# Blocks of ones ahead of the turn of the maxima, and out of the gates' expansion

## The diff under test

In L1X and L2X, `turn_max` of every unit but the first (which had it before) now issues four matmuls of ones into bank 2 ahead of its wait for the split maxima; since bank 2 is one of the banks that ScalarE reads, a wait for the exponential of the unit before on that bank stands ahead of them. The ten single matmuls of ones between the first group's expansions in L3F are taken out, and seven are put ahead of the turn of the second group's state. L3X is as it was.

```diff
                 def turn_max(j):
                     if j == 0:
+                        pe_hold(2, 4)
+                    elif L != L3X:
+                        pe.wait_ge(k_ex.sem, k_ex[L, j - 1, 0])
                         pe_hold(2, 4)
                     pe.wait_ge(k_m3.sem, k_m3[L, j])
...
                 for n in range(10):
-                    if g == 0:
-                        pe_hold(2, 1)
                     o = free(("spread", g, n))
...
             for g in G:
                 if g == 1:
+                    pe_hold(2, 7)
                     pe.wait_ge(i_taken.sem, i_taken["router", 0])
                 pe_turn_state(pe, L3X, g)
```

## The computation

```python
# cross-attention (masks and biases differ by layer)
q, k, v = split_heads(x @ Wq), split_heads(ctx @ Wk), split_heads(ctx @ Wv)
scores = einsum('bhqd,bhkd->bhqk', q, k) * scale + mask
attn = softmax(scores, axis=-1)
x = layernorm(x + merge(einsum('bhqk,bhkd->bhqd', attn, v)) @ Wo)

# last feed-forward
logits = gelu(xf @ router_w1 + router_b1) @ router_w2 + router_b2
topk_p, topk_i = top_k(softmax(logits), 2)
for _ in range(2):
    ctx = concatenate([integrated, v])
    shared_ctrl = gelu(ctx @ shared_w1 + shared_b1) @ shared_w2 + shared_b2
    ctrl = experts(repeat(ctx, 2), topk_i)   # gelu(ctx @ w1[e] + b1[e]) @ w2[e] + b2[e]
    # x_sh, v_sh from shared_ctrl, x_r, v_r from ctrl: sigmoid and softplus gates
    integrated, v = mix_and_halt(...)
refined = gelu(integrated @ refine_w1 + refine_b1) @ refine_w2 + refine_b2
x = layernorm(x + xf + integration_weight * refined)
```

## The kernel as it stood

| what | value |
|---|---|
| time, median of 3 runs | 5028.52 us (5012.5 to 5030.3) |
| the profiled execution's own time, and its span | 5026.36 us, 5024.7 us |
| TensorE matmuls busy | 4491.3 us (89%), x24652 |
| VectorE, ScalarE, GpSimd busy | 2635.5 us (52%), 1907.5 us (38%), 990.5 us (20%) |
| the ones' matmuls (line 172) | 324.9 us, x1220 |
| granted clock, L1X of the second pass, 1665 to 1675, 1685 to 1695, 1705 to 1715 | 1.00, 0.50, 1.00 |
| granted clock, L2X of the second pass, 1865 to 1915 | 1.00 |
| granted clock, L3F of the second pass, 2325 to 2335, 2335 to 2345, 2345 to 2355 | 1.00, 0.51, 0.98 |
| the same, 2355 to 2365, 2365 to 2375, 2375 to 2385, 2385 to 2395 | 0.88, 0.50, 0.60, 1.00 |

### Its profile

The page is one execution under the profiler, slowest core; times in us unless marked ns, Lnnn a source line. Parts: engine busy times, 40 slices in busy tenths (PEclk is TensorE's granted clock), DMA queues, the critical chain, the costliest instruction groups (busy, mean ns, idle before and its releaser), DMA issues. The chain is left out here.

```text
span 5024.7 us, 66198 instructions
## 1 busy us (share of the span) xinstructions
PE 4491.3 (89%) x24652; PEld 2349.4 (47%) x24652; DVE 2635.5 (52%) x5937; ACT 1907.5 (38%) x3552; POOL 990.5 (20%) x1124
## 2 busy tenths in 40 slices
PE   6898899889789889989979988998897898899899
PEld 4454444643445444464344544446434454444643
DVE  6656343644656534365465553436546665443654
ACT  3243222636324322264632432226463253222646
POOL 2121100322202110033220211003322021100332
PEclk9999999989999899998999989999999998899989
DMA  2000100000100010000010001000001000100000
GB/s 82 1 3 28 60 6 2 1 18 3 56 1 4 28 60 6 2 1 18 5 54 1 4 28 60 6 2 1 18 5 54 1 4 28 60 6 2 1 18 5
DMA packets 20921, 93.24 MB, mean 19 GB/s; under 512 B 5229, under 2 KB 14445, under 8 KB 17797
## 3 DMA queue, kind: packets, MB, share of 16 engines
q1 hardware_dynamic: 20580, 88.80, 4.7%
HBM read 86.70 MB, written 2.10 MB: 18 GB/s over the span
## 5 line engine op out<-in xcount | busy, mean ns | idle before, releaser
L223 POOL TENSOR_SCALAR rstd_e<-mean_var 128x4 f32<-128x4 f32 x120 | 27.5, 229 | 2346.5 <-DVE mean_var L189 2346.0
L2238 DVE TENSOR_TENSOR arena<-ps,arena 128x512 f32<-128x512 f32 x256 | 176.5, 691 | 459.0 <-ACT arena L2188 459.0
L2188 ACT ACTIVATE arena<-ps 128x512 f32<-128x512 f32 x288 | 172.0, 597 | 598.1 <-PE ps L2134 598.1
L1677 ACT ACTIVATE arena<-ps 77x512 f32<-77x512 f32 x384 | 196.4, 591 | 437.8 <-PE ps L1587 437.8
L172 PE MATMUL ps<-ones_bf 128*128 128x512 bf16 x1220 | 324.9, 405 | 10.1 <-DVE arena L359 3.5
L2597 PE MATMUL ps<-w_even,w_odd 128*128 128x512 f32 x640 | 304.4, 620 | 2.8 <-issue 2.8
L2133 PE MATMUL ps<-xT,w_even 128*128 128x512 f32 x576 | 302.4, 607 | 4.2 <-DVE arena L2225 4.2
L2140 PE MATMUL ps<-arena,w_even 128*128 128x512 f32 x576 | 294.9, 594 | 7.0 <-DVE arena L2238 4.7
L2134 PE MATMUL ps<-arena,w_even 128*128 128x512 f32 x512 | 262.3, 594 | 0.0
L785 PE MATMUL ps<-xT,w_even 128*128 128x512 f32 (+1 forms) x544 | 260.4, 601 | 0.4
L1870 PE MATMUL ps<-arena,w_odd 128*128 128x512 f32 x512 | 220.4, 592 | 0.0
(11 more groups left out here) (443 smaller groups left out, 9360.3 us busy)
## 6 DMA issues: line engine op xcount, KB each, us to landing
w_even<-in_w SPq DMA_DIRECT2D x4, 6916.0 KB, 20.1
w_even<-in_w SPq DMA_DIRECT2D x4, 3313.5 KB, 10.8
w_odd<-in_w SPq DMA_DIRECT2D x4, 2824.5 KB, 9.4
w_odd<-in_w SPq DMA_DIRECT2D x4, 2095.0 KB, 8.6
w_odd<-in_w SPq DMA_DIRECT2D x4, 2048.0 KB, 15.1
x_in<-in_x SPq DMA_DIRECT2D x10, 256.0 KB, 3.0
w_odd<-in_w SPq DMA_DIRECT2D x4, 577.0 KB, 3.3
result<-x_tok SPq DMA_DIRECT2D x8, 256.0 KB, 2.3
```

Of the source, the lines that this page charges most:

```text
L1677: nc.scalar.activation(m["PT"][j % 2][:, c, :], bank(2 + c)[0:KC, :], ACT.Exp, scale=scale)\
L2188: nc.scalar.activation(e_sg[i % 2], bank(i % 2), ACT.Silu).then_inc(e_silu.sem, 1)
L2238: j = nc.vector.tensor_tensor(e_h[i % 2], bank(2 + i % 2), e_sg[i % 2], ALU.mult)
```

## On the chip

New time over old: 0.9859, so faster.

The changed kernel takes 4959.41 us (median of 4 runs, 4950.44 to 4964.12), the kernel before 5029.41 us (5012.5 to 5045.67): 70 us less, ratio 0.9859 with a 95% interval of 0.9824 to 0.9894. The profiled execution took 4959.47 us, with a span of 4957.7 us.

What follows compares the result with a forecast made beforehand. TensorE, 89% busy and partly at half clock behind short waits, was taken to set the time where the change acts. Savings of 18, 12 and 16 us gave 46 less 3, discounted by nearly half: 5002 us, range 4978 to 5030.

Steps and rivals of the forecast that it cites:

- About three units of each pass save 1.55 us: First cross-attention: if the clock stays full, units take 7.25 instead of 8.80 us, saving 18 us in four passes.
- The holds fit into the wait: First cross-attention: four matmuls of ones, about 0.85 us at full clock, fit TensorE's 0.96 and 1.42 us waits.
- The second cross-attention keeps its clock, so waits of 0.82 us are harmless and the holds bring nothing there: Second cross-attention: clock stays 1.00 despite 0.82 us waits; holds bring nothing, cost about 0.1 us a unit, 3 us in all.
- The router, 12 us: Last feed-forward: seven holds fill the 2.32 us wait; the router's small products end about 3 us sooner, 12 us in four passes.
- The expansion of the experts' weights, 16 us for its ten holds taken out: Last feed-forward: removing ten holds from the 8.55 us expansion may save 4 us a pass, 16 us in all.
- The discount by nearly half: Whole sum, 46 us less 3, cut by nearly half: a clock drop may only move, masks may come to limit.
- The way to the slower side: First cross-attention: clock falls anyway, holds add 23 us in four passes, ending at 5051 us; chance of slower 0.07.

## Afterwards

### Why the prediction was right about the direction and wrong about the size

The prediction was 5002 us (4978 to 5030), and the time is 4959 us, outside its range: forecast 27 us less, measured 70 us less. It forecast the right mechanism, matmuls of ones (holds, whose result nobody reads) that keep TensorE's clock full, and two terms of its sum had the wrong size. A unit below is one sequence of 128 tokens in a cross-attention.

**The main cause of the outcome.** In the first of the two cross-attentions the clock fell to half in every pass, behind waits of about 1 us ahead of the turn of the maxima. Four matmuls of ones in each wait keep it full: the four passes of this layer went from 282.9 to 245.2 us, and with these holds alone the kernel took 4994.95 against 5025.82 us, 31 us less, the largest part of the 70. The new wait for the exponentials without the ones left the time as it was (ratio 1.0002), so it is the ones' work that does it.

**"About three units of each pass save 1.55 us", 18 us in all: the term that failed.** The prediction took 7.25 us as the length of a unit at full clock. That unit is the one that also projects the second group's queries, and it takes 7.25 us in the kernel after as well. A plain unit at full clock takes 5.62 us, against 8.80 us at half: 3.2 us saved for each unit, twice the stated size, and the layer gave 37.7 us instead of 18. The number of units was right: 37.7 us in four passes is 2.9 units of 3.2 us a pass. The kernel before had the right length too, in its first pass, by the timeline:

```profile
425.38 0.22 PE L1599 MATMUL ps<-ident_bf,arena 128*128 128x128 bf16 x1 [1.42 <-DVE arena L1751]
...
431.06 0.22 PE L1599 MATMUL ps<-ident_bf,arena 128*128 128x128 bf16 x1 [1.01 <-DVE arena L1751]
...
436.67 0.22 PE L1599 MATMUL ps<-ident_bf,arena 128*128 128x128 bf16 x1 [0.94 <-DVE arena L1751]
...
445.05 0.26 PE L1599 MATMUL ps<-ident_bf,arena 128*128 128x128 bf16 x1 [0.21 <-DVE arena L1751]
...
453.85 0.27 PE L1599 MATMUL ps<-ident_bf,arena 128*128 128x128 bf16 x1 [0.21 <-DVE arena L1751]
```

5.68 and 5.61 us at full clock, then 8.38 and 8.80 us.

**The holds fit into the wait: right.** With and without them a unit at full clock takes 5.62 us. In the second cross-attention they fit as well; only the unit that projects the heads got longer, from 7.25 to 7.50 us, 1 us in four passes where 3 us had been allowed.

**The second cross-attention keeps its clock, so waits of 0.82 us are harmless and the holds bring nothing there: not borne out.** Its granted clock before was 0.95, 0.98, 0.97 and 0.86 over the four passes; the prediction read the calmest of them, and from 1865 on, just behind a low stretch (0.66 from 1860 to 1865). With the holds there alone the kernel was 11 us faster (ratio 0.9982, interval 0.9969 to 0.9994). The layer's own sum (303.4 us after, 304.0 before) doesn't show it, because a pass that begins at half clock takes 78.7 us or more with or without the holds, and such passes fall out differently in each execution: two of four in the kernel after, one of four in the kernel before. What the holds do show is a clock of 1.00 in the later units of all passes; how many us that is worth stays open.

**The router, 12 us: right.** In the last feed-forward the seven holds cut the wait ahead of the second group's turn from 2.32 to 0.69 us, the 16 small products behind it from 3.58 to 1.95 us, and the stage by 10.4 us beside the kernel whose last feed-forward lacks only them. In the time, the seven holds alone gave a ratio of 0.9992, too small to tell from nothing.

**The expansion of the experts' weights, 16 us for its ten holds taken out: right, and somewhat low.** Without them it takes 2.89 us instead of 8.55 in the second pass, 5.7 us saved where 4 had been forecast. The forecast took the other group's 4.4 us as the floor, which was at half clock. With this removal alone the kernel took 5004.96 against 5025.82 us (3 to 23 us less by the interval), and the stage gave 22.9 us in four passes. The masks on GpSimd and the gate functions on ScalarE took nothing back that can be seen.

**The discount by nearly half: the second step that failed.** The terms added up to 43 us; 16 us of that (over a third, not half) were taken off for a clock drop that only moves and for masks that come to limit. Neither happened to an extent that matters: everything outside the first cross-attention and the last feed-forward grew by 4 us. Of the 43 us missed, 20 belong to the unit's wrong length, 16 to the discount, and about 5 to the feed-forward.

**The way to the slower side** needed the clock to fall in the first cross-attention in spite of the holds. In the kernel after it is 1.00 in three of four passes and 0.95 in the first, where the plain units still take 5.62 us.

### What to carry to other kernels

When a short loop of units loses its clock, compare units of like content at either clock before pricing the loss; a unit with an extra projection hides half of it, and one pass of four may be a poor sample. Dummy matmuls that fit into a wait cost nothing there (5.62 us a unit with and without them) and saved 3.2 us for each unit that had run at half clock. They have to go on to the end of the loop: with them in three of its seven units the clock still fell behind the last, for one to three units, and the kernel gained 10 us in place of 31. Where TensorE has no wait to fill, as in the expansion, they are pure cost: ten of them made 2.89 us into 8.55, part of it at half clock.

### What the hardware showed that had not been expected

In the first cross-attention the clock fell behind waits of no more than 1.42 us, in units where TensorE was busy for three quarters of the time: over 422 to 432 us of the kernel before it was busy for 7.53 of 10 us at a granted clock of 1.00, from 432 to 442 the clock was 0.77, and from 442 to 452 it was 0.50.

More surprising is how long it stays down. In the kernel with the new wait but no ones, TensorE was busy for 9.79 of every 10 us from 1672 to 1712 us, with a granted clock of 0.50 throughout, which is 1.2 of 2.4 GHz. The Trainium skill, in "TensorE: Matmul & The Clock Gate", section "What's actually happening", says of the gate that "the default state is throttled, and activity releases the throttle". The fall behind open waits goes the way of that sentence; the 40 us at 9.79 of 10 busy and half clock do not, if activity is read as the profile's busy time. So busy time in the profile, at half clock, is no sign that the clock is about to return. What in these units' matmuls the gate counts or misses, no run here shows.

The time of the kernel before spread from 4996.4 to 5052.14 us over 29 runs on one chip, 1.1%, and in the traces the sums of stages that an edit didn't touch moved too: the first cross-attention without holds took 271.5 to 283.3 us in its four passes, depending on how many of its plain units ran at half clock. After the change the four runs lay within 14 us.
